# Four adaLN and FFN layers on eight cores: W2's sums and the first down piece earlier, PSUM banks and orders changed in layers 1 and 3

## The diff under test

On ScalarE the cast of the first mixed x goes ahead of the second cast of W0. In layer 1 the second half's features are made before its turn, the convolution is cut in two around the gate transpose, the delta product stands before both back turns, its convolution uses banks 0, 1, 6, 7 instead of 4 to 7, and the window copies follow the features' copy. GpSimd sums W2 after the first half's gates, ahead of the wait for the second half, and waits for all of x2's low parts before it splits the first up piece; TensorE uses the sums ahead of the third z product. ScalarE casts the first down piece in two parts around two copies in layer 2, no longer after layer 3's copies. Layer 3's windows use banks 2 and 3 alone, its convolution banks 0, 1, 4, 5, and its back turns banks 6 and 7, so the second turn no longer waits for the context additions.

```diff
--- before.py
+++ after.py
@@ -260,17 +260,17 @@
 
             return psum[:, 4 + 2 * h:6 + 2 * h, :].rearrange("p k (s r) -> p (k s) r", s=S // 2)
 
-        def win_ps(q):
-
-            return psum[:, (q + 2) % T, :].rearrange("p (b m) -> p b m", b=NB)
-
-        def conv_bank(h, g):
-
-            return ((0, 1, 4, 5), (4, 5, 6, 7))[h][g]
-
-        def conv_ps(h, gp):
-
-            first_bank = conv_bank(h, 2 * gp)
+        def win_ps(layer, q):
+
+            return psum[:, ((2, 3, 0, 1), (2, 3, 2, 3))[layer][q], :].rearrange("p (b m) -> p b m", b=NB)
+
+        def conv_bank(layer, h, g):
+
+            return ((0, 1, 4, 5), (0, 1, 6, 7) if layer == 0 else (0, 1, 4, 5))[h][g]
+
+        def conv_ps(layer, h, gp):
+
+            first_bank = conv_bank(layer, h, 2 * gp)
             return psum[:, first_bank:first_bank + 2, 0:BP * P].rearrange("p g (b m) -> p g b m", b=BP)
 
         def conv_base(gp):
@@ -279,13 +279,17 @@
         def feat_ps(h):
             return psum[:, 2, 0:HT * NF1].rearrange("p (t f) -> p t f", t=HT)
 
-        def back_ps(u):
-
-            return psum[:, (u + 2) % T, :].rearrange("p (s b c) -> p s b c", s=S, c=2 * CG)
-
-        def back_part(u, g, b):
-
-            return psum[:, (u + 2) % T, :].rearrange("p (s q b g o) -> p q s b g o", s=S, q=G, b=BP, g=2)[:, :, :, b, g, :]
+        def back_bank(layer, u):
+
+            return psum[:, ((2, 3, 0, 1), (6, 7, 6, 7))[layer][u], :]
+
+        def back_ps(layer, u):
+
+            return back_bank(layer, u).rearrange("p (s b c) -> p s b c", s=S, c=2 * CG)
+
+        def back_part(layer, u, g, b):
+
+            return back_bank(layer, u).rearrange("p (s q b g o) -> p q s b g o", s=S, q=G, b=BP, g=2)[:, :, :, b, g, :]
 
         def tokens_of(v, u):
 
@@ -471,13 +475,15 @@
             small_low(B1S, *small_b1)
 
 
+            pool.wait_ge(gated_done, 1)
+            link(nc_sum(w_sum[:], raw[:, W2, 0], raw[:, W2, 1], ALU.add))
+            link(nc_sum(w_sum[:], w_sum[:], raw[:, W2, 2], ALU.add))
+            nc_sum(w_sum[:], w_sum[:], raw[:, W2, 3], ALU.add).then_inc(w2_summed, 1)
             pool.wait_ge(gated_done, HALVES)
             pool.wait_ge(agg2_ready, 1)
             mixing_matrix(nc.gpsimd, 2)
-            link(nc_sum(w_sum[:], raw[:, W2, 0], raw[:, W2, 1], ALU.add))
-            link(nc_sum(w_sum[:], w_sum[:], raw[:, W2, 2], ALU.add))
-            nc_sum(w_sum[:], w_sum[:], raw[:, W2, 3], ALU.add).then_inc(w2_summed, 1)
             small_low(B2S, *small_b2)
+            pool.wait_ge(x2_lo, 2 * HALVES)
             for n in range(up_piece(0), PIECES):
                 piece_low(n)
 
@@ -588,38 +594,39 @@
                     if k == S - 1 and n == 2 and s % 2:
                         last.then_inc(z0_done, 1)
 
-            def do_turn(h, ready):
-
-                pe.wait_ge(ready, S * (h + 1))
-                if h:
-                    pe.wait_ge(conv_based, GP if ready is x1_done else T + GP)
+            def do_turn(layer, h):
+
+                pe.wait_ge((x1_done, x3_done)[layer], S * (h + 1))
+                if h and layer == 0:
+                    pe.wait_ge(conv_based, GP)
                 for b in range(h * HB, (h + 1) * HB):
-                    last = nc.tensor.transpose(win_ps(b // NB)[:, b % NB, :], res[:, b * G:(b + 1) * G].rearrange("p g s c -> p (g s c)"),
+                    last = nc.tensor.transpose(win_ps(layer, b // NB)[:, b % NB, :], res[:, b * G:(b + 1) * G].rearrange("p g s c -> p (g s c)"),
                                                ident)
                     if b % NB == NB - 1:
                         last.then_inc(turned, 1)
 
-            def do_conv(layer, h):
+            def do_conv(layer, h, shifts=range(SHIFTS)):
 
 
                 pe.wait_ge(win_kept, T * layer + HT * (h + 1))
-                for d in range(SHIFTS):
+                for d in shifts:
                     for g in range(G):
                         rows = slice(GR * g, GR * (g + 1))
                         for pair in range(G):
                             b = h * HB + BP * pair
-                            last = product(psum[GR * pair:GR * (pair + 1), conv_bank(h, g), 0:BP * P]
+                            last = product(psum[GR * pair:GR * (pair + 1), conv_bank(layer, h, g), 0:BP * P]
                                            .rearrange("p (b m) -> p b m", b=BP),
                                            bands[rows, layer, d, :], win[rows, b:b + BP, d:d + P],
                                            d == 0, d == SHIFTS - 1)
-                last.then_inc(convolved, 1)
+                if SHIFTS - 1 in shifts:
+                    last.then_inc(convolved, 1)
 
             def do_back(layer, u):
 
                 pe.wait_ge(conv_based, T * layer + u + 1)
                 for g in range(2):
                     for b in range(BP):
-                        last = nc.tensor.transpose(back_part(u, g, b), conv_base(u % GP)[:, g, b], ident)
+                        last = nc.tensor.transpose(back_part(layer, u, g, b), conv_base(u % GP)[:, g, b], ident)
                 last.then_inc(conv_turned, 1)
 
             def do_context():
@@ -653,7 +660,7 @@
             do_context()
             for k in range(S):
                 if k == S - 1:
-                    do_turn(0, x1_done)
+                    do_turn(0, 0)
                 for n in range(3):
                     do_z0(1, k, n, range(2))
             for k in range(S):
@@ -696,13 +703,14 @@
 
             pe.wait_ge(loaded["later"], 16)
             do_feat(0)
-            do_turn(1, x1_done)
             do_feat(1)
-            do_conv(0, 1)
+            do_turn(0, 1)
+            do_conv(0, 1, range(2))
             do_gated_turn(0)
-            do_back(0, 2)
+            do_conv(0, 1, range(2, SHIFTS))
             pe.wait_ge(small_split, B1S)
             do_delta(0)
+            do_back(0, 2)
             do_back(0, 3)
             pe.wait_ge(feat_kept, 1)
             do_feat(2)
@@ -755,12 +763,13 @@
             do_z(1, (0,))
             do_delta(1)
             do_z(1, (1,))
+            pe.wait_ge(w2_summed, 1)
+            pe.wait_ge(a2_summed, 1)
+            pe.wait_ge(x2_done, S)
+            do_sums(range(S + 1))
             do_z(2)
             pe.wait_ge(x2_done, 2 * S)
             spread_bias2(6)
-            pe.wait_ge(w2_summed, 1)
-            pe.wait_ge(a2_summed, 1)
-            do_sums(range(S + 1))
             pe.wait_ge(mix_ready, HALVES + 1)
             do_mid_mix(0)
             do_z(3)
@@ -773,10 +782,10 @@
             pe.wait_ge(bias_added, HALVES)
             pe.wait_ge(spread_kept, 1)
             do_mix2(1, range(S))
-            do_turn(0, x3_done)
+            do_turn(1, 0)
             do_adapters(1)
             do_conv(1, 0)
-            do_turn(1, x3_done)
+            do_turn(1, 1)
             do_back(1, 0)
             do_back(1, 1)
             do_conv(1, 1)
@@ -882,8 +891,8 @@
                                             scale=mixp[:, MIXP["of_tile"]][:, t:t + 1])
             last.then_inc(bias_kept, 1)
             w0_high(0)
+            x_high(0)
             w0_high(1)
-            x_high(0)
             w0_high(2)
             x_high(1)
             x_high(2)
@@ -892,7 +901,7 @@
 
             def keep_win(layer, q):
                 act.wait_ge(turned, T * layer + q + 1)
-                nc.scalar.copy(win[:, quad(q), 1:P + 1], win_ps(q)).then_inc(win_kept, 1)
+                nc.scalar.copy(win[:, quad(q), 1:P + 1], win_ps(layer, q)).then_inc(win_kept, 1)
 
             def piece_high(n, chunks=range(S)):
 
@@ -908,7 +917,7 @@
 
             def keep_conv(u):
                 act.wait_ge(conv_turned, u + 1)
-                nc.scalar.copy(tokens_of(conv_all, u), back_ps(u)).then_inc(conv_kept, 1)
+                nc.scalar.copy(tokens_of(conv_all, u), back_ps(0, u)).then_inc(conv_kept, 1)
 
             small_high("later", *small_a2)
             act.wait_ge(filled, 3)
@@ -916,11 +925,9 @@
             keep_win(0, 1)
             piece_high(W2)
             small_high("lora", *small_b1)
+            piece_high(up_piece(0), range(3))
             keep_conv(0)
             keep_conv(1)
-            piece_high(up_piece(0), range(3))
-            keep_win(0, 2)
-            keep_win(0, 3)
 
             def exp_gates(h):
                 act.wait_ge(gate_shifted, h + 1)
@@ -941,11 +948,13 @@
                 nc.scalar.copy(feat[:, HT * h:HT * (h + 1), :], feat_ps(h)).then_inc(feat_kept, 1)
 
             keep_feat(0)
+            keep_win(0, 2)
+            keep_win(0, 3)
             exp_gates(0)
             keep_gated(0)
             keep_conv(2)
+            keep_conv(3)
             split_x2(0)
-            keep_conv(3)
             keep_feat(1)
             exp_gates(1)
 
@@ -963,11 +972,13 @@
             keep_z(0)
             split_x2(1)
             keep_z(1)
+            keep_sums()
             small_high("lora", *small_b2)
             piece_high(up_piece(0), range(3, S))
```

(12 more changed lines are left out.)

## The program it belongs to

```python
def reference(x, cond, ...):
    x = x + ffn0(cond0(x))   # layer 0: mixed 32x32 weights by batch, 512x512 weight plus 16 rank-16 updates
    x = x + ffn1(cond1(x))   # layer 1: grouped conv (9 taps, 4 groups) plus context, then a LoRA mixture:
                             #   logits = flat @ router_w.T, top 2 of 4, softmax gates, delta = sum gate * (x A B) * 4
    x = x + ffn2(cond2(x))   # layer 2: mixed weights by batch, x @ weight.T + bias, LoRA by batch
    x = x + ffn3(cond3(x))   # layer 3: grouped conv plus context, then
                             #   h = gelu(x @ inter_w + inter_b)   (512 -> 2048, tanh form)
                             #   out = h @ output_w + output_b     (2048 -> 512)
    return x
# cond1, cond3: conv_general_dilated(x, w, padding 4, groups 4) + (c @ c_weight.T)[:, :, None] + bias
# cond0, cond2: att = softmax(MLP(c)); out = einsum(att-mixed w, x) + att-mixed bias
```

## The kernel as it stood

| | |
|---|---|
| median of 3 runs | 189.74 us (189.58 to 189.81) |
| profiled execution | 188.81 us, span 187.0 us on its slowest core |
| TensorE busy | 166.6 us (89%) |
| VectorE, ScalarE, GpSimd busy | 62.5, 68.8, 66.5 us |
| chain that ended last | PE 80%, DVE 6%, ACT 4%, DMA 3%, POOL 3%, issue 2% |
| GpSimd idle | 12.30 us before 51.69; 19.38 us before 83.65 |
| W2's sums on GpSimd | three additions of 1.29 to 1.30 us, from 52.69 to 56.73 |
| granted TensorE clock, 37 to 89.5 us | 1.00 |
| granted TensorE clock, 89.5 to 99.6, 99.6 to 104, 104 to 106 us | 0.61, 0.50, 0.65 |

### Profiler output for the unedited kernel

The page is one execution under the profiler, slowest core; times in us unless marked ns, Lnnn a source line. Parts: engine busy times, 40 slices in busy tenths (PEclk is TensorE's granted clock), DMA queues, the critical chain, the costliest instruction groups (busy, mean ns, idle before and its releaser), DMA issues.

```text
span 187.0 us, 3371 instructions; the slowest of 8 cores (184.8 to 187.0 us)
## 1 busy us (share of the span) xinstructions
PE 166.6 (89%) x1425; PEld 138.4 (74%) x1425; DVE 62.5 (33%) x139; ACT 68.8 (37%) x130; POOL 66.5 (36%) x63
## 2 busy tenths in 40 slices
PE   7999989986799999799106999999999999999992
PEld 7758879864799997699005788888888888888881
DVE  2189825248643685450007011101111101111133
ACT  3422804563366212446074026325272450122200
POOL 2030992930097700019965002808246090000000
PEclk9999999999999999999855799999999999999999
DMA  6999982000004260000552500050320000000014
GB/s 160 267 304 316 317 277 79 5 4 0 4 2 124 103 224 4 4 0 2 202 182 86 207 0 0 0 224 4 133 91 0 0 0 4 0 0 0 0 56 168
DMA packets 4254, 16.61 MB, mean 89 GB/s; under 512 B 528, under 2 KB 1552, under 8 KB 2960
## 3 DMA queue, kind: packets, MB, share of 16 engines
q1 hardware_dynamic: 3888, 16.00, 25.5%
q10 hardware_dynamic: 352, 0.40, 0.6%
HBM read 15.35 MB, written 1.05 MB: 88 GB/s over the span
## 4 chain that ended last, share of the span: by engine, by line
PE 80%; DVE 6%; ACT 4%; DMA 3%; POOL 3%; issue 2%; DVEq 0%; POOLq 0%
PE psum L487 77%; DMA piece_raw<-in_pieces 3%; POOL piece_lo L444 3%; PE psum L597 2%; ACT piece_hi L907 2%; PE psum L622 1%; DVE residual L1185 1%; DVE turned_lo L1189 1%; DVE hidden_lo L1251 1%; ACT turned_hi L937 1%; ACT windows L895 1%; DVE residual L1119 0%; DVE rows L1256 0%; DVE conv_with_context L1133 0%; PE psum L684 0%
## 5 line engine op out<-in xcount | busy, mean ns | idle before, releaser
L444 POOL TENSOR_TENSOR piece_lo<-piece_raw,piece_hi 128x512 fp32r<-128x512 f32 x36 | 45.8, 1311 | 57.8 <-ACT piece_hi L907 57.8
L1251 DVE TENSOR_TENSOR hidden_lo<-scratch,hidden_hi 128x512 fp32r<-128x512 f32 x16 | 12.8, 811 | 80.7 <-ACT hidden_hi L997 80.7
L487 PE MATMUL psum<-hidden_hi,piece_hi 128*128 128x512 f32 x64 | 26.3, 412 | 10.2 <-DVE hidden_lo L1251 10.2
L992 ACT ACTIVATE scratch<-psum,later_pack 128x512 f32<-128x512 f32 x16 | 11.0, 690 | 50.3 <-PE psum L487 49.9
L487 PE MATMUL psum<-hidden_hi,piece_lo 128*128 128x512 f32 x64 | 26.2, 410 | 0.0
L487 PE MATMUL psum<-hidden_lo,piece_hi 128*128 128x512 f32 x64 | 26.2, 410 | 0.0
L487 PE MATMUL psum<-turned_hi,piece_hi 128*128 128x512 f32 (+1 forms) x104 | 24.8, 352 | 1.1 <-issue 1.1
L487 PE MATMUL psum<-turned_hi,piece_lo 128*128 128x512 f32 (+1 forms) x104 | 23.6, 343 | 0.0
L487 PE MATMUL psum<-turned_lo,piece_hi 128*128 128x512 f32 (+1 forms) x104 | 23.6, 342 | 0.0
L487 PEld LDWEIGHTS psum<-hidden_hi,piece_hi 128*128 128x128 f32 x64 | 12.5, 196 | 13.7 <-issue 10.6
L907 ACT CAST piece_hi<-piece_raw 128x512 fp32r<-128x512 f32 x36 | 19.6, 621 | 7.4 <-DMA piece_raw<-in_pieces 7.4
(11 more groups left out here) (148 smaller groups left out, 205.5 us busy)
## 6 DMA issues: line engine op xcount, KB each, us to landing
piece_raw<-in_pieces SPq DMA_DIRECT2D x9, 1024.0 KB, 5.8
merge_pack<-in_merge SPq DMA_DIRECT2D x2, 512.0 KB, 5.6
rows<-in_xr SPq DMA_DIRECT2D x1, 1024.0 KB, 9.8
piece_raw<-in_w SPq DMA_DIRECT2D x2, 512.0 KB, 11.3
residual<-in_x SPq DMA_DIRECT2D x2, 512.0 KB, 13.4
lora_pack<-in_lora SPq DMA_DIRECT2D x1, 512.0 KB, 18.6
out<-rows SPq DMA_DIRECT2D x2, 256.0 KB, 2.0
first_pack<-in_first SPq DMA_DIRECT2D x1, 268.0 KB, 2.8
```

The source lines that it names most:

```text
L444: last = nc.gpsimd.tensor_tensor(part["lo"], raw[:, n % RAW_SLOTS, q], part["hi"].bitcast(F32), ALU.subtract)
L487: return nc.tensor.matmul(dst, lhsT, rhs, start=start, stop=stop)
L992: nc.scalar.activation(hidden[:, f % 2], up_ps(f), ACT.Gelu_apprx_tanh, bias=later[:, LATER["interb"]][:, f:f + 1]).then_inc(gelu, 1)
L1251: nc.vector.tensor_tensor(hid["lo"][:, slot], hidden[:, f % 2], hid["hi"][:, slot].bitcast(F32), ALU.subtract).then_inc(hid_lo, 1)
```

## Timing with the edit

The edit saved 8.3% of the run time.

The kernel after takes 174.06 us (median of 4 runs, 173.45 to 174.53), the kernel before 189.78 us beside it (189.58 to 189.91): ratio 0.9171, 95% interval 0.9136 to 0.9205. The profiled execution took 173.72 us, span 171.9 us on its slowest core, core 0, where before it was core 4 with 187.0 us.

What follows compares the result with a forecast made beforehand. TensorE was taken to bound the kernel, 89% busy and 80% of the chain, so only its waits could be won. Terms 9.6 + 2.9 + 1.2 + 1.5 = 15.2 us gave 174.5 us, range 172.8 to 177.5.

Steps and rivals of the forecast that it cites:

- The stall, 9.6 us forecast: TensorE's 10.21 us wait between layer 3's up and down products: first gelu near 87.3 instead of 96.7, 0.6 us left.
- The clock, 2.9 us forecast: Behind the stall, at granted clock 0.50: twelve down products took 5.26 us instead of about 2.6, next up group 0.3 more.
- Layer 3, 1.2 us forecast: The 1.47 us wait before layer 3's second turn goes, as its windows no longer need the context add's banks.
- Layer 1, 1.5 us forecast: The 1.83 us wait before the third feature product shrinks; earlier gates pay a new window wait of about 1 us; net.
- The early cast order at the start: ScalarE's early cast order was said to bring at most 0.3 us and was counted as 0.

## Review

### Why the prediction was right

It forecast 174.5 us (172.8 to 177.5); the kernel takes 174.06, from 189.78 (ratio 0.9171, 0.9136 to 0.9205).

**The main cause.** Layer 3's down products had waited 10.21 us, because ScalarE's fixed list put the cast of the second down piece in front of the first gelu, and that piece could be loaded only when the first down piece, cast last thing, had been split. The change casts the first down piece over 20 us sooner, in layer 2, so both casts find their data and the wait is gone. With this cast alone put back late, the kernel after took 186.48 us, and TensorE idled 10.35 us again. With the early sums and the early cast alone added to the kernel before, it took 178.24 us (ratio 0.9428), with the old waits of layers 1 and 3 all there. That it is the order on ScalarE and not the early split as such was shown by moving one line of the kernel before: with the second down piece cast behind the first two gelus it took 178.01 us, no wait at the first down product, though ScalarE still stood 3.88 us for the piece. The Trainium skill, TensorE: Matmul & The Clock Gate, in "Architectural detail: the array is 16× 32×32, not 1× 128×128", calls ScalarE's queue strictly first in, first out; the trace agrees, as the gelu had its input and came only after the wait.

**The stall, 9.6 us forecast.** The stage up to the first down product became 10.27 us shorter. The forecast put the first gelu at 87.3 in the old times, 7.5 us behind the first up product (79.81), and left 0.6 us of wait. The gelu came 7.30 us behind it (84.97 and 77.67), so that step held; the wait behind it is the term that was mis-sized. The first down product starts when VectorE has made the low part of the gelu's result, and that subtraction took 0.77 us where it took 1.52 before:

```profile
98.02 1.52 DVE hidden_lo L1251
```

```profile
86.34 0.77 DVE L1261 TENSOR_TENSOR hidden_lo<-scratch,hidden_hi 128x512 fp32r<-128x512 f32 x1 [4.59 <-ACT hidden_hi L1007]
```

(first line before, second after). From the gelu's start to the first down product passed 3.0 us before (96.66 to 99.67) and 2.29 after (84.97 to 87.26). Why the subtraction was twice as long is not shown; GpSimd was splitting a piece beside it in both. The shorter layers 1 and 3 have no part in it: with the early sums and the early cast alone the gelu came 7.29 us behind the first up product too, and TensorE did not wait.

**The clock, 2.9 us forecast.** Behind the stall twelve down products took 5.26 us at a granted clock of 0.50, which is the level of 1.2 GHz, after TensorE had idled 10.2 us. In the profiled slowest cores the stretch from the first down product to the last became 2.59 us shorter (84.04 to 81.45), and in the kernel before with 40 filler products in the stall by 2.91 (81.13). The forecast had halved the 5.26 us to 2.6; at a granted clock of 1.00 the twelve took 2.87, so they alone bring 2.39. Over the eight cores the gain lies between 1.1 and 2.9 us (82.57 to 84.03 before, 81.09 to 81.44 after). The run with the fillers settles the cause: TensorE was kept busy, the down products began no sooner, the clock was 1.00, and the same twelve products took 2.87 us. The same page of the Trainium skill, in "What's actually happening", lists 1.2 GHz for an idle engine and 2.4 GHz for a busy one; the trace agrees, with 0.427 and 0.233 us from one 512-wide product to the next.

**Layer 3, 1.2 us forecast.** The wait of 1.47 us before the second turn went, and the stage shortened by 1.18. With layer 3's old PSUM banks alone put back (one run), the part from its first convolution to the first up product took 7.53 us instead of 6.29, the old wait of 1.47 us in it. This step held in cause, and in size on the slowest core; over the eight cores the stage takes 8.12 to 8.88 us after, 9.44 before.

**Layer 1, 1.5 us forecast.** The stage gave 1.61 us: the wait before the third feature product fell from 1.83 to 0.82 us, those around the gates from 0.83 to 0.36 together, and one of 0.25 us before the turn went, against 0.73 us of new wait for the windows before the convolution, 1 us in the forecast. That makes 1.0 us; the other 0.6 are spread over shorter stretches of work and short gaps, as with the feature products, 1.16 us in one go where the two halves took 0.68 each. No run took the layer's edits apart, so their shares come from the two traces alone; with none of them, in the kernel before with only the early sums and the early cast, the stage took 11.31 us again. The early cast order at the start, counted as 0, has not been isolated.

**What the forecast missed: 0.32 us lost in layer 2.** It had the earlier split free of charge. GpSimd now works from 58.40 to 68.92, across VectorE's short steps in front of layer 3's first turn, one of them takes over twice as long, and TensorE waits 0.18 us for VectorE before that turn. VectorE's timeline after:

```profile
61.35 1.09 DVE L1217 TENSOR_TENSOR conv_with_context<-conv_with_context,adapter_chosen 48x256 f32<-48x256 f32 x1
62.37 1.64 DVE L1123 SCALAR_TENSOR_TENSOR residual<-psum,weight_sums,residual 128x256 f32<-128x256 f32 x4
64.04 1.07 DVE L1224 TENSOR_TENSOR midT_split<-conv_with_context,midT_split 48x256 fp32r<-48x256 f32 x1
```

and in the kernel with the first down piece cast late, where GpSimd is idle from about 65 on:

```profile
62.82 1.07 DVE L1216 TENSOR_TENSOR conv_with_context<-conv_with_context,adapter_chosen 48x256 f32<-48x256 f32 x1
63.82 1.65 DVE L1122 SCALAR_TENSOR_TENSOR residual<-psum,weight_sums,residual 128x256 f32<-128x256 f32 x4
65.50 0.42 DVE L1223 TENSOR_TENSOR midT_split<-conv_with_context,midT_split 48x256 fp32r<-48x256 f32 x1
```

The subtraction with both inputs in SBUF takes 1.07 us beside GpSimd's and 0.42 without it; the addition with one input in PSUM takes the same in both. Layer 2 took 21.75 us after, 21.40 with the cast late, 21.43 before, and each of the eight cores shows this within 0.04 us; with the early sums and the early cast alone it took 21.73 to 21.75 in seven cores and 23.23 in one. So the loss comes with the early cast and not with the other edits. The Trainium skill, SBUF — State Buffer, in "Who interferes with whom", says that a VectorE instruction with two SBUF inputs contends with a GpSimd instruction that reads SBUF, and one with at most one does not; the traces agree.

The misses of +0.67 at the stall, -0.32 in layer 2 and -0.3 at the clock nearly cancel, so it is luck that the sum is closer than its terms.

**W2's sums** close no stall, they serve the place of the cast: with them alone put back late the kernel took 176.33 us, with the stall still closed, but ScalarE stood 2.40 us for the first down piece's load and layer 2 took 1.75 us longer, in three of the eight cores 2.85.

### What to carry to other kernels

An engine with a fixed list waits for whatever stands next in it, so ask of each prefetch cast what it blocks if its load is late; either its load is freed earlier or it goes behind the work that is ready, and here the one moved line was worth 11.2 of the 15.7 us by the runs' medians (189.21 to 178.01). Price a long TensorE stall with the slow products behind it, here 2.6 to 2.9 us on 10.2 in the slowest core, and as little as 1.1 in another. Compare stages between the same two instructions, since whole spans on eight cores also carry the load phase, and look at all cores, since the stall and the slow products behind it differ between them.

### What the runs showed of the hardware

- How soon the load phase lets layer 1 begin varies by core and by run: the first feature product started between 36.28 and 38.21 us over the eight cores after, and as late as 40.43 in a core of another run. The slowest core of a run is mostly the one that began late (in five of the eight profiles), so the profile with layer 3's banks put back has a span 2.8 us longer (174.7 against 171.9), of which 1.71 lie ahead of layer 1.
- At a granted clock of 1.00 products of 512 columns followed each other every 0.233 us, at 0.50 every 0.427: the half clock cost a factor of 1.83, not 2.
- 9.5 us of filler products in the stall moved its end by 0.3 us and were worth 2.6 us by the trace from layer 1 on, 1.5 us by the medians (187.7 against 189.21).
- How much slow time a stall leaves behind it varies by core: over the eight cores of the kernel before, idle for 9.19 to 10.21 us, the twelve down products behind it took 4.32 to 5.26 us.
